# Both attentions of a two-layer gated kernel rewritten: mask added by TensorE, maxima read from PSUM, split sums, outputs scaled instead of weights

## The chip, the cores and the metric

The kernel runs on one core of a Trainium2 chip. The metric is device time in microseconds: the time of one execution on that core, as a median over runs. The engines are TensorE (PE, with PEld for its weight loads), VectorE (DVE), ScalarE (ACT), GpSimd (POOL) and SyncE (SP, which here only issues DMAs).

## What is computed

The input x is 4 batches of 512 rows of 256 numbers. Two layers follow, each an attention over 64 context rows per batch and a feed-forward part, each added to x after scaling by tanh of a gate:

```
x = x + tanh(g_xattn[0]) * sigmoid_attention(layernorm(x), ctx, ctx)     # 16 heads of 16, no softmax
x = x + tanh(g_ffn[0])   * experts(layernorm(x))                         # 8 experts, the best one per row, three matmuls, gelu
x = x + tanh(g_xattn[1]) * softmax_attention(layernorm(x), ctx, ctx, mask)
x = x + tanh(g_ffn[1])   * ffn(layernorm(x))                             # best of 2 experts, and a shared one, relu

# softmax attention, per batch and head
scores = einsum(q, k) / sqrt(16);  scores = where(mask == 0, -1e9, scores)
out = softmax(scores) @ v;         out @ Wo + bo
```

## The kernel before

Everything stays in one program of four stages, each a block in which every engine has its own list of instructions and waits for the others by semaphores. x lies in SBUF as 16 tiles of 128 rows (4 per batch). Matmuls run in a rounded 32-bit format; to keep precision each operand is split into a rounded part (hi) and the rest (lo), and `mm3` issues three matmuls, hi x hi, hi x lo and lo x hi. So every operand costs a copy that rounds (usually on ScalarE) and a subtraction (on VectorE).

**Both attentions** are one function, `attention_phase`, with L = 0 (sigmoid) and L = 1 (`soft`). It first loads and splits the weights, projects the context to keys and values, and spreads the keys (`spread`, `spread_lo`): 16 copies, one for each head, each multiplied by a column of `head_rows` that is zero outside that head's rows, so that a full 128-row matmul gives the scores of single heads. `layernorm_stats` (lines 53 to 72) computes mean, variance and the inverse root by three Newton steps: 8 statistics instructions and 14 small ones on 128x4, all on VectorE; ScalarE then scales x (`norm_1` before the attention, `norm_2` after it, for the routing). `input_T` and `rows_T` transpose, `q_proj` and `project` are the two projections.

In the sigmoid attention one batch follows another. Scores come in pairs of heads (`attend`), two PSUM banks take turns, the results go through Sigmoid on ScalarE into `prob` and from there into the weighting with `vz`. `output_parts` on VectorE makes both hi and lo of the output from PSUM.

In the softmax attention the loop runs over 16 tiles (line 520 on VectorE, 744 on TensorE; `TICKS` 27 with the tail). For tile n: TensorE computes the scores of all heads (`scores`, 6 matmuls of 512 columns) into banks 6 and 7; VectorE clamps them with the mask into `sc` (line 527) and takes the maxima of 16 heads (533); GpSimd subtracts the maxima (207); ScalarE takes exp (355); VectorE sums and inverts (538, 539); GpSimd multiplies by the inverse (211); TensorE transposes the weights (672), ScalarE copies them (361). After 4 tiles TensorE weights the values (`weighted`), and in later ticks come the projection, with two more matmuls for its bias, `residual_batch`, `norm_2` and the logits for the routing. The scores of the next tile wait for the clamp (`cl_ok`) alone. Each engine's list is written out by hand, tick by tick, and an engine does nothing out of its order.

**The experts** (`experts_phase`) sort rows by expert into slots of 256 rows; for every slot two hidden layers (8 and 4 groups of 128 units) and an output layer. Each hidden group is accumulated in PSUM bank 2 or 3 (`2 + m % 2`), read by ScalarE (gelu) into a buffer of two, and split by VectorE. The first slot of an expert also splits that expert's weights. **The last FFN** (`last_ffn_phase`) is built in the same way with relu, 8 groups a unit, with units for the shared expert and slots for the routed ones; its weights are streamed in during its first two units. A group's matmuls wait for the activation two groups back:

```
pe.wait_ge(gelu_ok, s * BL + m + 1)
last = mm3(nc, ps[:, 2 + m % 2, 0:SLOT], w1_hi[:, m, c], w1_lo[:, m, c], gT_hi[:, c], gT_lo[:, c], ...)
```

## Time and profile before

| | us |
|---|---|
| median of 3 runs (lowest, highest) | 901.43 (899.49, 903.12) |
| the profiled execution | 901.64 |
| its span | 900.2 |

| stage | from, to (us of the span) |
|---|---|
| sigmoid attention | 0 to 139.2 |
| routing and experts | 139.2 to 463.7 |
| softmax attention | 463.7 to 660.1 |
| routing and last FFN | 660.1 to 900.2 |

All rows are of one profiled execution. A row of the timeline gives start, duration (of one instruction, or from the first to the last of several), engine, line, operation, output and inputs, shapes and count; what stands in brackets is the idle time of that engine before it and what ended it. Matmuls are pipelined: their durations overlap, and what a matmul costs in a row of many is the distance between two starts.

### The profile page before, as it was taken

To read this page: it belongs to the slowest core of one execution; us is meant where nothing else is said; L and a number is where in the kernel's file an instruction comes from. 1 tells how busy PE (TensorE), PEld (TensorE's weight loads), DVE (VectorE), ACT (ScalarE), POOL (GpSimd) and SP (SyncE) were. 2 spreads that over 40 slices of the span, in tenths; PEclk is the share of its full clock that TensorE was granted. 3 is DMA by queue.
4 is the path that set the end of the run, shared out by engine and by line. 5 is a ranking of instruction groups with operands and counts; after the bars stand their busy time and mean duration, and the time that the engine had idled before them with its cause. 6 is when DMAs were issued, how large, how long until landed. Compare 5 with 4: busy or idle time off the path is not lost. (4 is left out here: it accounts for less than half of the span.)

```text
span 900.2 us, 14857 instructions
## 1 busy us (share of the span) xinstructions
PE 695.8 (77%) x4920; PEld 632.5 (70%) x4921; DVE 534.0 (59%) x1357; ACT 338.4 (38%) x586; POOL 175.2 (19%) x209
## 2 busy tenths in 40 slices
PE   4577851287899988999833567786648899999998
PEld 3456531287899988999822345565647799999997
DVE  4666434075754477544818888884357655565556
ACT  4534431053532265323524344433224333333331
POOL 1000004400001000100021376552026011012500
PEclk9589985598999999999966687887559999999999
DMA  8910004442530135410012000000037110111202
GB/s 289 416 78 1 1 0 168 179 137 104 191 100 23 35 108 189 150 39 26 17 47 70 23 24 1 0 1 1 1 110 223 50 47 27 44 47 47 82 1 93
DMA packets 20930, 71.79 MB, mean 80 GB/s; under 512 B 4097, under 2 KB 8450, under 8 KB 16802
## 3 DMA queue, kind: packets, MB, share of 16 engines
q1 hardware_dynamic: 13730, 49.76, 15.5%
q0 software_dynamic: 7168, 21.63, 8.1%
q8 instruction: 16, 0.26, 0.1%
q14 instruction: 16, 0.13, 0.0%
HBM read 44.65 MB, written 26.74 MB: 79 GB/s over the span
## 5 line engine op out<-in xcount | busy, mean ns | idle before, releaser
L1024 ACT ACTIVATE e_h<-psum,e_be 128x256 f32<-128x256 f32 x144 | 67.7, 474 | 154.0 <-PE psum L50 150.8
L48 PE MATMUL psum<-e_h_hi,e_w_hi 128*128 128x256 f32 x384 | 110.3, 287 | 5.4 <-DVE e_w_lo L1091 4.7
L1296 ACT ACTIVATE f_h<-psum,f_b 128x256 f32<-128x256 f32 x136 | 63.8, 473 | 125.3 <-PE psum L50 118.9
L49 PE MATMUL psum<-e_h_lo,e_w_hi 128*128 128x256 f32 x384 | 107.9, 281 | 0.0
L50 PE MATMUL psum<-e_h_hi,e_w_lo 128*128 128x256 f32 x384 | 107.8, 281 | 0.0
L1083 DVE CAST e_h_hi<-e_h 128x256 fp32r<-128x256 f32 x144 | 43.4, 301 | 92.9 <-ACT e_h L1024 90.5
L48 PE MATMUL psum<-f_w_hi,f_h_hi 128*128 128x256 f32 x272 | 78.1, 287 | 3.2 <-DVE f_h_lo L1349 3.1
L48 PEld LDWEIGHTS psum<-e_h_hi,e_w_hi 128*128 128x128 f32 x384 | 72.3, 188 | 8.9 <-DVE e_w_lo L1091 8.1
L50 PE MATMUL psum<-f_w_hi,f_h_lo 128*128 128x256 f32 x272 | 76.7, 282 | 0.0
L49 PE MATMUL psum<-f_w_lo,f_h_hi 128*128 128x256 f32 x272 | 76.6, 282 | 0.0
L49 PEld LDWEIGHTS psum<-e_h_lo,e_w_hi 128*128 128x128 f32 x384 | 72.4, 189 | 0.0
L50 PEld LDWEIGHTS psum<-e_h_hi,e_w_lo 128*128 128x128 f32 x384 | 72.4, 189 | 0.0
L48 PE MATMUL psum<-e_gT_hi,e_w_hi 128*128 128x256 f32 x192 | 60.2, 314 | 15.2 <-issue 7.5
L1085 DVE TENSOR_TENSOR e_h_lo<-e_h,e_h_hi 128x256 fp32r<-128x256 f32 x144 | 61.2, 425 | 4.9
L1349 DVE TENSOR_TENSOR f_h_lo<-f_h,f_h_hi 128x256 fp32r<-128x256 f32 x136 | 57.9, 426 | 4.7
L49 PE MATMUL psum<-e_gT_lo,e_w_hi 128*128 128x256 f32 x192 | 55.9, 291 | 0.0
L50 PE MATMUL psum<-e_gT_hi,e_w_lo 128*128 128x256 f32 x192 | 55.7, 290 | 0.0
L48 PEld LDWEIGHTS psum<-f_w_hi,f_h_hi 128*128 128x128 f32 x272 | 51.2, 188 | 4.0 <-DVE f_h_lo L1349 4.0
L48 PEld LDWEIGHTS psum<-e_gT_hi,e_w_hi 128*128 128x128 f32 x192 | 38.1, 199 | 19.1 <-issue 16.6
L49 PEld LDWEIGHTS psum<-f_w_lo,f_h_hi 128*128 128x128 f32 x272 | 51.4, 189 | 0.0
L50 PEld LDWEIGHTS psum<-f_w_hi,f_h_lo 128*128 128x128 f32 x272 | 51.2, 188 | 0.0
L1347 DVE CAST f_h_hi<-f_h 128x256 fp32r<-128x256 f32 x136 | 40.3, 297 | 15.2 <-ACT f_h L1296 12.5
(288 smaller groups left out, 1942.5 us busy)
## 6 DMA issues: line engine op xcount, KB each, us to landing
e_w_raw<-in_W SPq DMA_DIRECT2D x18, 1024.0 KB, 5.6
xs<-zeros SPq DMA_DIRECT2D x6, 1024.0 KB, 8.9
ys<-zeros SPq DMA_DIRECT2D x6, 1024.0 KB, 13.5
w_raw<-in_fw SPq DMA_DIRECT2D x12, 512.0 KB, 4.1
ys<-e_yo POOLq DMA_DIRECT2D x14, 256.0 KB, 2.8
e_xg<-xs POOLq DMA_DIRECT2D x13, 256.0 KB, 3.3
e_w_raw<-in_W SPq DMA_DIRECT2D x6, 512.0 KB, 8.0
ys<-x_norm POOLq DMA_DIRECT2D x10, 256.0 KB, 2.5
```

Of the source, the lines that this page charges most:

```text
L48: nc.tensor.matmul(out, wh, xh, start=start, stop=False)
L49: nc.tensor.matmul(out, wh, xl, start=False, stop=False)
L50: return nc.tensor.matmul(out, wl, xh, start=False, stop=stop)
L1024: nc.scalar.activation(h32[:, m % 2], ps[:, 2 + m % 2, 0:SLOT], ACT.Gelu, bias=be[:, m:m + 1]).then_inc(gelu_ok, 1)
L1083: nc.vector.tensor_copy(h_hi[:, m], h32[:, m % 2]).then_inc(hh_ok, 1)
L1085: nc.vector.tensor_tensor(h_lo[:, m], h32[:, m % 2], f32(h_hi[:, m]), ALU.subtract).then_inc(hl_ok, 1)
L1296: nc.scalar.activation(h32[:, m % 2], ps[:, 2 + m % 2, 0:SLOT], ACT.Relu, bias=b1[:, f * MH + m:f * MH + m + 1]).then_inc(relu_ok, 1)
L1347: nc.vector.tensor_copy(h_hi[:, m], h32[:, m % 2]).then_inc(hh_ok, 1)
L1349: nc.vector.tensor_tensor(h_lo[:, m], h32[:, m % 2], f32(h_hi[:, m]), ALU.subtract).then_inc(hl_ok, 1)
```

## The change

The two attentions become two functions.

In both, `layernorm_stats` is gone: VectorE does the statistics and two small operations, and GpSimd the Newton steps (`normalise`), 15 dependent operations on 128x4 for each of 8 norms. In the sigmoid attention GpSimd also scales x; ScalarE takes over the hi part of the output; the keys are spread by 8 operations over 32 rows each, into tiles that GpSimd has zeroed; TensorE's order within a batch is new; the zeros for the scratch memory in HBM are made after the first norm; its semaphores are cleared in the next stage.

In the softmax attention the mask becomes a summand (`off`, 0 or -2^100), added by one more matmul per bank with an identity; VectorE takes the maxima straight from PSUM and subtracts them from PSUM into `sc`; GpSimd halves the 64 weights of a head three times by adding and VectorE sums the last 8; the weights are transposed as exp left them, and the inverse sums, transposed and spread over rows by TensorE (`weights_T`, `weights_rows`), scale the output of the weighting. The output bias is added to x by GpSimd. The scores of the next tile wait for the subtraction (`sub_ok`). The loop has 24 ticks. The first gathers and the load of the next stage's weights are placed differently.

In both FFNs the ring of PSUM banks and buffers for hidden groups grows from 2 to 4 (banks 2, 3, 6, 7), and the row products move to bank 1. Some scratch tiles of the routing reuse others.

```diff
+HIDDEN_BANKS = (2, 3, 6, 7)
+def normalise(nc, pool, mv, half, tmp, rstd, shift, step, count):
...
+    link(nc.gpsimd.tensor_scalar(half, mv[:, :, 1], EPS, -0.5, ALU.add, ALU.mult))
     for _ in range(3):
-        link(nc.vector.tensor_tensor(tmp, rstd, rstd, ALU.mult))
-        link(nc.vector.tensor_tensor(tmp, tmp, half, ALU.mult))
-        link(nc.vector.scalar_tensor_tensor(out=rstd, in0=tmp, scalar=1.5, in1=rstd, op0=ALU.add, op1=ALU.mult))
+        link(nc.gpsimd.tensor_tensor(tmp, rstd, rstd, ALU.mult))
+        link(nc.gpsimd.tensor_tensor(tmp, tmp, half, ALU.mult))
+        link(nc.gpsimd.tensor_scalar(tmp, tmp, 1.5, None, ALU.add))
+        link(nc.gpsimd.tensor_tensor(rstd, tmp, rstd, ALU.mult))
+    link(nc.gpsimd.tensor_tensor(shift, mv[:, :, 0], rstd, ALU.mult))
+    return nc.gpsimd.tensor_scalar(shift, shift, -1.0, None, ALU.mult), count
...
+def sigmoid_attention(nc, k, io):
+    NORMS = [(0, 0), (1, 0), (2, 0), (0, 1), (3, 0), (1, 1), (2, 1), (3, 1)]
...
+            def normalised(q, b, out, done):
+                for i in range(TB):
+                    last = nc.gpsimd.tensor_scalar(out[:, i, :], k["x"][:, b * TB + i, :], ln_rstd[:, q, i:i + 1], ln_shift[:, q, i:i + 1],
+                                                   ALU.mult, ALU.add)
+                last.then_inc(done, 1)
...
+            for s in range(B + 1):
+                if s < B:
+                    scores(s, range(0, 2))
+                if s + 1 < B:
+                    q_proj(s + 1)
+                if s < B:
+                    scores(s, range(2, 5))
+                    weighted(s, 0)
+                    scores(s, range(5, PAIRS))
+                if s >= 1:
+                    rows_T(s - 1)
+                if s < B:
+                    weighted(s, 1)
+                if s + 2 < B:
+                    input_T(s + 2)
+                if s >= 1:
+                    logits(s - 1)
+                if s < B:
+                    pe.wait_ge(ql_ok, min(s + 2, B))
+                    if s >= 1:
+                        pe.wait_ge(lg_ok, s)
+                    project(s)
...
+def softmax_attention(nc, k, io):
...
+            def denominators(n):
+                pool.wait_ge(p_ok, n + 1)
+                h = KEYS // 2
+                nc.gpsimd.tensor_tensor(half[:], sc[:, n % 3, :, 0:h], sc[:, n % 3, :, h:], ALU.add).then_inc(half_ok, 1)
+                pool.wait_ge(half_ok, 2 * n + 1)
+                nc.gpsimd.tensor_tensor(half[:, :, 0:h // 2], half[:, :, 0:h // 2], half[:, :, h // 2:], ALU.add).then_inc(half_ok, 1)
+                pool.wait_ge(half_ok, 2 * n + 2)
...
+                nc.gpsimd.tensor_tensor(part[:, n % 2], half[:, :, 0:h // 4], half[:, :, h // 4:h // 2], ALU.add).then_inc(sum_ok, 1)
...
+            def shifted(n):
+                dve.wait_ge(s_done, n + 1)
+                s = ps[:, 6:8, :].rearrange("p c (h n) -> p (c h) n", h=HPC)
+                nc.vector.tensor_reduce(top[:], s, AX.X, ALU.max).then_inc(mx_ok, 1)
+                dve.wait_ge(mx_ok, n + 1)
+                if n >= 3:
+                    dve.wait_ge(pt_done, n - 2)
+                    dve.wait_ge(sum_ok, n - 2)
+                nc.vector.tensor_tensor(sc[:, n % 3], s, top[:, :, None].to_broadcast([P, HEADS, KEYS]), ALU.subtract).then_inc(sub_ok, 1)
...
+            def output_scaled(b):
+                dve.wait_ge(pv_done, b + 1)
+                dve.wait_ge(rc_ok, b + 1)
...
+                nc.vector.tensor_tensor(o32, ps[:, 2:4, :], rdb, ALU.mult).then_inc(os_ok, 1)
...
             def scores(n):
...
                 if n:
-                    pe.wait_ge(cl_ok, n)
+                    pe.wait_ge(sub_ok, n)
                 t = slice(i * P, (i + 1) * P)
                 for c in range(C):
-                    last = mm3(nc, ps[:, 6 + c, :], qT_hi[:, b % 2, c, t], qT_lo[:, b % 2, c, t],
-                               kz_hi[:, b, c, :], kz_lo[:, b, c, :], True, True)
+                    mm3(nc, ps[:, 6 + c, :], qT_hi[:, b % 2, c, t], qT_lo[:, b % 2, c, t], kz_hi[:, b, c, :], kz_lo[:, b, c, :], True, False)
+                    last = nc.tensor.matmul(ps[:, 6 + c, :], ident_r[:], off[:, i, None, :].to_broadcast([P, HPC, KEYS]),
+                                            start=False, stop=True)
...
+            def weights_rows(b):
+                pe.wait_ge(rt_ok, b + 1)
+                for c in range(C):
+                    last = nc.tensor.matmul(ps[:, 4 + c, :], sel[:, c * P:(c + 1) * P], rdT, start=True, stop=True)
+                last.then_inc(rb_done, 1)
...
+            for n in range(TICKS):
+                b, r = divmod(n, TB)
+                if r == 1 and 0 <= b - 1 < B:
+                    weights_rows(b - 1)
+                if 1 <= n < NT + 1:
+                    probs_T(n - 1)
+                if n + 1 < NT and r < TB - 1:
+                    scores(n + 1)
+                if r == 0:
+                    if b + 1 < B:
+                        input_T(b + 1)
+                    if 0 <= b - 1 < B:
+                        weights_T(b - 1)
+                        weighted(b - 1)
+                if r == 2:
+                    if b + 1 < B:
+                        q_proj(b + 1)
+                    if 0 <= b - 2 < B:
+                        rows_T(b - 2)
+                if r == 3:
                     if n + 1 < NT:
                         scores(n + 1)
+                    if 0 <= b - 2 < B:
+                        logits(b - 2)
+                    if 0 <= b - 1 < B:
+                        project(b - 1)
...
-                        last = mm3(nc, ps[:, 2 + m % 2, 0:SLOT], w1_hi[:, m, c], w1_lo[:, m, c], gT_hi[:, c], gT_lo[:, c], c == 0, c == C - 1)
+                        last = mm3(nc, ps[:, HIDDEN_BANKS[m % RING], 0:SLOT], w1_hi[:, m, c], w1_lo[:, m, c], gT_hi[:, c], gT_lo[:, c], c == 0, c == C - 1)
```

In the excerpts `normalised` and `denominators` are in GpSimd's list, `shifted` and `output_scaled` in VectorE's, and `scores`, `weights_rows` and the loops over `s` and `n` in TensorE's.

## Rows read from the trace of the kernel before

**Rows 1.** Profile page: busy us and share by engine; TensorE's busy tenths in 40 slices.
```profile
PE 695.8 (77%) x4920; PEld 632.5 (70%) x4921; DVE 534.0 (59%) x1357; ACT 338.4 (38%) x586; POOL 175.2 (19%) x209
...
PE   4577851287899988999833567786648899999998
```
**Rows 2.** Busy time by stretch: from:to, length, engines (instructions), clock, DMA share, GB/s.
```profile
0.00:139.20 139.20, 92.96 (x468) 69.27 (x469) 73.12 (x250) 59.24 (x102) 4.25 (x15) 0.84 0.33 127
62.10:86.20 24.10, 19.00 (x111) 13.71 (x110) 16.12 (x59) 11.35 (x19) 0.00 (x0) 0.98 0.00 1
463.70:660.10 196.40, 125.70 (x660) 100.55 (x660) 136.75 (x309) 76.96 (x108) 79.26 (x50) 0.74 0.06 18
500.00:557.40 57.40, 35.87 (x160) 25.65 (x160) 47.04 (x86) 26.79 (x34) 36.68 (x23) 0.78 0.07 19
```
**Rows 3.** Timeline of VectorE, softmax attention, and one reduction of the experts' routing.
```profile
500.06 1.22 DVE L527 SCALAR_TENSOR_TENSOR sc<-psum,cap 128x1024 f32<-128x1024 f32 x1
...
515.04 1.21 DVE L538 TENSOR_REDUCE den<-sc 128x16 f32<-128x1024 f32 x1
...
605.65 1.23 DVE L527 SCALAR_TENSOR_TENSOR sc<-psum,cap 128x1024 f32<-128x1024 f32 x1 [1.02 <-PE psum L50]
606.90 1.22 DVE L533 TENSOR_REDUCE top<-sc 128x16 f32<-128x1024 f32 x1
...
140.41 0.29 DVE L851 TENSOR_REDUCE e_top<-lg 128x16 f32<-128x128 f32 x1 [1.38 <-POOL e_inside L828]
```
**Rows 4.** Timeline of a norm at the end of the sigmoid attention, VectorE then ScalarE.
```profile
129.62 0.16 DVE L72 SCALAR_TENSOR_TENSOR ln_shift<-ln_mv,ln_rstd 128x4 f32<-128x4 f32 x1
...
129.82 2.07 ACT L296 ACTIVATE x_norm<-x_res,ln_shift,ln_rstd 128x256 f32<-128x256 f32 x4 [10.13 <-DVE ln_shift L72]
```
**Rows 5.** Timeline of TensorE and ScalarE, a hidden layer of the last FFN.
```profile
740.67 0.38 PE L48 MATMUL psum<-f_gT_hi,f_w_hi 128*128 128x256 f32 x1
740.89 0.28 PE L49 MATMUL psum<-f_gT_lo,f_w_hi 128*128 128x256 f32 x1
...
742.22 0.38 PE L48 MATMUL psum<-f_gT_hi,f_w_hi 128*128 128x256 f32 x1
...
740.15 0.47 ACT L1296 ACTIVATE f_h<-psum,f_b 128x256 f32<-128x256 f32 x1 [0.36 <-PE psum L50]
```
**Rows 6.** Waits in the experts (160 to 456 us): us in total, times, longest.
```profile
PEld psum L48 <- DVE e_w_lo L1091: 8.1, 12, 1.0
```
**Rows 7.** GpSimd: timeline, and f_tick from the groups by line.
```profile
1.94 0.19 POOL L223 TENSOR_SCALAR_AFFINE_SELECT head_rows<-head_rows 128x8 f32<-128x8 f32 x1
2.20 0.19 POOL L226 TENSOR_SCALAR_AFFINE_SELECT head_rows<-head_rows 128x8 f32<-128x8 f32 x1
...
463.98 0.95 POOL L201 MEMSET vz<- 128x1024 f32 x1
...
523.24 1.91 POOL L211 TENSOR_TENSOR sc<-sc,rden 128x1024 f32<-128x1024 f32 x1
...
L1279 POOL TENSOR_TENSOR f_tick<-f_tick 128x1 f32<-128x1 f32 x1 | 0.4, 407 | 2.0 <-DMA ys<-x_norm 2.0
```
**Rows 8.** Timeline of TensorE: scores at two clocks, transposition, weighting, logits.
```profile
541.39 0.63 PE L49 MATMUL psum<-kz_lo,qT_hi 128*128 128x512 f32 x1
541.82 0.63 PE L50 MATMUL psum<-kz_hi,qT_lo 128*128 128x512 f32 x1
...
526.61 0.40 PE L50 MATMUL psum<-kz_hi,qT_lo 128*128 128x512 f32 x1
526.84 0.39 PE L48 MATMUL psum<-kz_hi,qT_hi 128*128 128x512 f32 x1
...
83.30 1.95 PE L633 MATMUL psum<-rw,xrT 128*128 128x8 f32 x16 [0.58 <-DVE x_res L436]
...
569.04 1.93 PE L682 MATMUL psum<-pT,vz 128*32 128x512 f32 x16
```
**Rows 9.** Timeline of TensorE in the tail: first of the last 24 logits' matmuls.
```profile
654.58 0.34 PE L48 MATMUL psum<-rw_hi,xT_hi 128*128 128x2 f32 x1 [2.46 <-DVE xT_lo L403]
```

More of the change, by code:

```diff
@@ L300, in _, with spread @@
+            act.wait_ge(odd_ok, 1)
+            act.wait_ge(kT_ok, 1)
+            act.wait_ge(kz0, 2)
+            def spread(j):
+                for a in range(2):
+                    r = slice(2 * HD * j, 2 * HD * (j + 1))
+                    nc.scalar.activation(kz_hi[r, :, :, j, a, :].rearrange("p c b n -> p (c b) n"),
+                                         kT[r].rearrange("p c b n -> p (c b) n"), ACT.Copy, scale=odd[r, a:a + 1]).then_inc(kzh_ok, 1)
             spread(0)
-            if soft:
-                norm_1(0)
+            spread(1)
@@ L667, in probs_T @@
[L667 to L682 removed]
+                    if n >= 2:
+                        pe.wait_ge(p_ok, n - 1)
```

1274 lines of the change are left out of this document (714 added, 560 removed).

## The prediction

> **What bounds the kernel now.** I read the page for the share of each engine, then the stages (busy time in stretches cut where the names of the tiles change), and then, stage by stage, the instructions in order of time. Over the whole span no engine is at its limit: TensorE 77%, VectorE 59% [rows 1]. The stages differ, though. Sigmoid attention takes 139.2 us with TensorE busy for 93.0 of them; one batch in its middle takes 24.1 us. Softmax attention takes 196.4 us with VectorE at 70% (136.75 us) and TensorE at 64% (125.70) and a mean clock of 0.74 [rows 2]. In the two FFN stages between and behind them (slices 9 to 20 and from 31 on) TensorE is busy at 8 or 9 tenths, bar single slices [rows 1]; in the attentions work goes from engine to engine. The profiled execution took 901.64 us, its span 900.2 us, and the median of the runs is 901.43 us; I sum against 901.6 and what lies around the span (1.4 us) stays.
>
> The softmax stage has three parts. From 463.7 to the first clamp at 500.06 it sets up; the sixteen clamps run from 500.06 to 606.9, 106.8 us; then 53.2 us of tail run one thing after another [rows 3]. In the loop a tile costs VectorE a clamp, a maximum and a sum, 1.21 to 1.22 us each, and a reciprocal; each layer norm adds, after its statistics, 14 tiny operations of 0.16 us at 0.2 us from start to start [rows 3, 4].
>
> **Part 1: the FFN ring, 2 banks to 4.** Matmuls of 256 columns start 0.12 us apart (eleven such distances from 740.89 to 742.22), but at every second group of six the first takes 0.38 us instead of 0.28 and the next starts 0.22 us behind it: the group at 740.67 began just after the relu that began at 740.15 (0.47 us) had emptied its bank [rows 5]. Twelve matmuls take 1.54 us rather than 12 x 0.119 = 1.43, so 0.12 us with the start's own slip; three such places in each slot's first layer give 0.36 us. With four banks the bank has been free for a group's time. Executed slots: 12 in the experts, 17 units in the last FFN. All would give 29 x 0.36 = 10.4 us. But in the 6 first slots of experts TensorE's weight loads wait for e_w_lo, 12 times, 8.1 us [rows 6], so a gain there is mostly waited out; the first two units of the last FFN lie under the stream of weights, and in the last two VectorE adds gathered rows between hidden tiles and sets the pace. I count 6 + 13 = 19 slots, 19 x 0.36 = 7. Cover if I am wrong: none is needed, a bound of 0 and 10.4. The bank of the row products and the reused scratch tiles change no duration: **-7 us** (0 to -10.4).
>
> **Part 2: what a norm costs on GpSimd.** In both attentions VectorE keeps bn_stats, bn_aggr and two tiny operations (2.3 us of its time) and GpSimd does 15 dependent ones on 128x4. No such operation is in the trace. From below: an affine_select of 128x8 takes 0.19 us and its dependent successor starts 0.26 us after it; from above: the one tiny two-input operation, f_tick, takes 0.41 us, with the same 0.07 for the wait 0.48 [rows 7]. The operations of 1024 elements (memset 0.95 us with one stream, 1.91 with two inputs) scale with what they move and so leave little fixed time, so I take 0.33, nearer the lower row: 4.9 us a norm (3.9 to 7.2), where VectorE took 2.6. The sigmoid stage also moves the scaling of x, 4 x 128x256, there: between a quarter of the memset (0.24) and of the two-input operation (0.48) I take 0.4 each, 1.6 us, for 2.07 on ScalarE [rows 4, 7]. The page "GPSIMD Engine Reference" of the Trainium skill, section 4.1, speaks against this: it wants elementwise work on VectorE, GpSimd being about twice as slow; twice 2.6 us would be 5.2, as against my 4.9, and the sum 3 us worse.
>
> **Part 3: sigmoid attention.** What it gives: work of TensorE for a batch is scores 24 x 0.23 = 5.5, query projection 12 x 0.23 = 2.8, output projection 24 x 0.12 = 2.9, weighting 2.1, two transpositions 2.0 and logits 1.95, with the holes between them about 18 us where 24.1 pass [rows 2, 8]. The holes before (3 to 4 us ahead of each projection, while oT is split, and while ScalarE does xq) are covered by the new order, with transposition and logits behind the last weighting. What it costs: two norms in one iteration keep GpSimd for 2 x 6.5 us, and input_T(3) and all behind it in TensorE's queue (logits, projection) wait for the second. Followed through: scores begin at 30 (before 31.7), because the first norm ends at 15 + 1.6 under V's projection; the iterations then take 23, 22, 18 and 16 us (ends 53, 75, 93, 109.5), and the tail is statistics 2.3, norm 4.9 + 1.6, transposition 1.9, copy 1.0, logits 3.6 at the low clock: 125.8, to 139.0 before. Zeros are now filled 16 us later and their stores end near 53, well inside the stage. kz_hi and kz_lo are filled by GpSimd in the shadow of the loads; the spread goes from 16 to 8 operations but sits beside TensorE's projections. **-13 us**; five norms lie in series, so 3.9 us a norm gives -18 and 7.2 gives -2.
>
> **Part 4: softmax attention.** Per tile VectorE loses the clamp's max/min pass over SBUF only in name: maximum and subtraction both read PSUM now, 2 x 1.22; the sum shrinks from 1.21 to 0.29 (a 128x128 reduce into 16) [rows 3]; GpSimd's subtraction and scaling (1.91 each) [rows 7] become three adds of 512, 256, 128, some 1.9 us, off the path. But a new wait comes: the next scores wait on sub_ok, that is on maximum and subtraction both, where they waited on the clamp alone; and there are 8 matmuls for 6. The ring scores, maximum, subtraction costs 8 x 0.23 + 2.45 = 4.4 us a tile at 2.4 GHz and 6.0 at 1.2 GHz (0.43 apart) [rows 8].
> Walked through per batch at the high clock: batch 0 takes 25.0 us (statistics and add in tick 2, and scores of the next batch wait for q_lo, 1.9 us late); batch 1 29.3 (new: weights_T 0.5, weighted 1.9, broadcast of the reciprocals, 2 fp32 matmuls of 512, bounded by weighted's 1.93 for 8 in four column groups, so 1.8, its copy 1.0, before output_scaled, with the next tile's maximum queued behind it on VectorE); batch 2 31.1 (residual waits for the projection; norm ahead of denominators on GpSimd, which delays reciprocals); batch 3 to its last subtraction 26.2. Sum 111.6, to 106.8 before: +4.8. Before ran at a mean of 0.78 of the clock in the first half [rows 2]; TensorE will be busier, so I add 6 us, not the 25 of an all-slow loop (below).
> Setup: the gather starts 1.3 us earlier, but GpSimd makes vz, sel and the second gather before the first norm, 13.4 + 4.9; first scores end at 37.0 after the stage's start, first clamp before at 36.4: +0.6.
> Tail from the last subtraction: exp 1.1, transposition 1.0, copy 1.0, weights_T 1.0, weighted 1.9, broadcast 1.8, copy 1.0, scaling 1.2, hi 1.0, lo 1.2, projection 5.1 (low clock), residual 1.3, statistics 2.3, norm 4.9, scaling 2.1, transposition 1.9, hi 1.0, lo 1.2, logits 5.7 (before from 654.58 to the end of the stage) [rows 9], hops 0.9: 38.8, to 53.2 before, where the residual, norm and transposition of two batches followed one another: -14.4. The projections lose their two bias matmuls of 8 each, and GpSimd adds the bias to x in a slack of its own. The load of the next stage's weights now waits for ol_ok, 12 us into the tail, with 26 us left for its 4.3 us: nothing. **-3 us** (+12 to -13).
>
> **Sum**: 901.6 - 7 - 13 - 3 = 878.6; I say **878**.
>
> **The rivals.** (A) *Forecast*, 878, own range 866 to 892: 0.47. (B) *All of it at the favourable end*: 0.26 us a step, every slot gains, the loop at the high clock: -10.4, -18, and -3 - 4 - 6 = -13, so 860. For it: the affine_select rows, and a busier TensorE. Against: the tile ring is new and serial. 0.30. (C) *GpSimd's tiny operations bound it*, the slower side: nine norms lie on the path (5 and 4), each step of d us more costs 9 x 15 x d. The gain of 23.6 turns into a loss over 0.5% (4.5 us) at d = 0.21, so from 0.54 us a step; at 0.60 it is 878 + 36 = 914. For it: f_tick's 0.41 for a single element [rows 7]; against: that row lies below the point. 0.08. (D) *The clock*: TensorE waits 2.45 us in every tile of the ring; where before it waited 2.9 us for the clamp, the matmuls were 0.43 us apart again [rows 8]. All at 1.2 GHz: 16 x 8 x 0.20 = 25.6 us, 20 more than I added: 898. The page "TensorE: Matmul & The Clock Gate" of the Trainium skill, "HAM oscillation", says work broken by waits falls to the low clock again and again; it would make this the likely case. The rows show both levels in the same loop. 0.11, split 0.03 faster, 0.05 within 0.5%, 0.03 slower. (E) *The ring does nothing*, the 0.22 us being another cost of a bank change: 885, 0.04; against it, odd groups change banks without it.
>
> **Range and chances.** 852 to 899 leaves out C, the upper part of D and the lowest of B, 0.17 together. About 0.5% (4.5 us) is what a measurement of this kernel can tell from no change. Faster: A 0.47, B 0.30, E 0.04, D 0.03, together 0.84. Same: D's 0.05. Slower: C 0.08 and D 0.03, 0.11.
>
> **What would show it.** After: groups of six all 0.71 us apart in the FFN; sigmoid stage ending near 126, a batch at 18 to 22; GpSimd's 128x4 operations at 0.33 from start to start; the sixteen maxima over some 115 us; 39 us from the last subtraction to the next stage. It is wrong if a norm takes 7 us, if scores stay at 0.43 us apart, or if the softmax loop falls under 100 us, which would mean that waits I laid in series overlap.

## The result

The changed kernel takes 915.48 us (median of 10 runs, 911.75 to 921.09), the kernel before 901.59 us in the same measurement: a ratio of 1.0157, interval 1.013 to 1.0183. It is 14 us slower where 24 us faster was forecast (878, range 852 to 899). The profiled execution took 913.69 us, span 912.2.

The stages, by busy time in stretches of the changed kernel (columns as in [rows 2]): sigmoid attention, routing and experts, softmax attention, its loop from the first maximum to the last subtraction, its tail, last FFN.

```profile
0.00:131.90 131.90, 90.00 (x468) 68.06 (x469) 53.47 (x139) 46.54 (x70) 58.01 (x169) 0.87 0.34 134
131.90:452.50 320.60, 253.72 (x2070) 248.42 (x2070) 176.41 (x418) 120.86 (x217) 40.56 (x74) 0.92 0.31 104
452.50:673.70 221.20, 143.51 (x692) 112.97 (x692) 114.51 (x213) 83.20 (x116) 96.75 (x193) 0.75 0.06 17
489.90:615.60 125.70, 92.34 (x460) 69.27 (x460) 77.55 (x121) 54.12 (x66) 58.44 (x109) 0.85 0.00 1
615.60:673.70 58.10, 33.77 (x168) 29.32 (x168) 14.39 (x34) 10.95 (x16) 8.60 (x33) 0.65 0.06 18
673.70:912.20 238.50, 215.34 (x1722) 211.99 (x1722) 143.65 (x382) 81.42 (x159) 49.51 (x70) 0.95 0.23 73
```

| stage | before | forecast | after |
|---|---|---|---|
| sigmoid attention | 139.2 | -13 | 131.9 (-7.3) |
| routing and experts | 324.5 | ring: -7 | 320.6 (-3.9) |
| last FFN | 240.1 | with both FFNs | 238.5 (-1.6) |
| softmax: setup to first tile | 36.4 | +0.6 | 37.4 (+1.0) |
| softmax: sixteen tiles | 106.8 | +10.8 | 125.7 (+18.9) |
| softmax: tail | 53.2 | -14.4 | 58.1 (+4.9) |

So 24.8 us come into the softmax stage and 12.8 go elsewhere, 12.0 in all. VectorE is relieved as meant: 114.51 us busy in the softmax stage, where it was 136.75 [rows 2]. TensorE took over as the busiest engine of that stage, 143.51 for 125.70. In the loop its busy time went from 75.3 to 92.3 us while its idle time hardly changed (31.6 and 33.4 us): relief for an engine was no relief for the loop.

### The profile page after: what moved, and what is told of

Same layout as the page of the kernel before. It is cut to its first block and busy times, and to the rows that moved or that the text cites. A ratio compares the mean times of both kernels' runs of the same rounds, so it can differ in the third digit from the quotient of the medians.

```text
span 912.2 us, 15124 instructions
## 1 busy us (share of the span) xinstructions
PE 702.6 (77%) x4952; PEld 641.4 (70%) x4953; DVE 488.0 (54%) x1150; ACT 332.0 (36%) x562; POOL 244.8 (27%) x506
## 5 line engine op out<-in xcount | busy, mean ns | idle before, releaser
L49 PE MATMUL psum<-f_w_hi,f_h_hi 128*128 128x256 f32 x272 | 80.9, 298 | 8.5 <-DVE f_h_lo L1632 8.2
L49 PE MATMUL psum<-e_gT_hi,e_w_hi 128*128 128x256 f32 x192 | 56.1, 292 | 15.5 <-issue 7.4
L49 PEld LDWEIGHTS psum<-f_w_hi,f_h_hi 128*128 128x128 f32 x272 | 53.1, 195 | 10.9 <-DVE f_h_lo L1632 10.8
L51 PE MATMUL psum<-e_gT_hi,e_w_lo 128*128 128x256 f32 x192 | 55.1, 287 | 0.0
L50 PEld LDWEIGHTS psum<-f_w_lo,f_h_hi 128*128 128x128 f32 x272 | 53.6, 197 | 0.0
L51 PEld LDWEIGHTS psum<-f_w_hi,f_h_lo 128*128 128x128 f32 x272 | 53.1, 195 | 0.0
## 6 DMA issues: line engine op xcount, KB each, us to landing
ys<-zeros SPq DMA_DIRECT2D x6, 1024.0 KB, 14.4
```

Source lines behind the costliest of these rows:

```text
L49: nc.tensor.matmul(out, wh, xh, start=start, stop=False)
L50: nc.tensor.matmul(out, wh, xl, start=False, stop=False)
L51: return nc.tensor.matmul(out, wl, xh, start=False, stop=stop)
```

## What the profile of the changed kernel shows

**GpSimd's small operations** take 0.20 to 0.23 us and start 0.28 to 0.31 apart; a norm's 15 steps take 4.2 us. The scaling of x, four tiles, follows. GpSimd's timeline, sigmoid attention:

```profile
121.24 0.20 POOL L65 TENSOR_TENSOR a_ln_tmp<-a_ln_tmp,a_ln_half 128x4 f32<-128x4 f32 x1
121.53 0.22 POOL L66 TENSOR_SCALAR a_ln_tmp<-a_ln_tmp 128x4 f32<-128x4 f32 x1
...
26.66 3.98 POOL L171 TENSOR_SCALAR a_xq<-x_res,a_ln_rstd,a_ln_shift 128x256 f32<-128x256 f32 x4
...
122.73 2.17 POOL L171 TENSOR_SCALAR x_norm<-x_res,a_ln_rstd,a_ln_shift 128x256 f32<-128x256 f32 x4
```

The scaling is 2.17 us at best and 3.98 at worst, where 1.6 was taken.

**In the softmax loop** the wait after each batch is the longest. The scores of tile 5 are issued by 525.07 and end at 525.46, and their maximum is taken at 532.84. Timeline of all engines:

```profile
525.07 0.39 PE L935 MATMUL psum<-s_off,s_ident_r 128*128 128x512 f32 x1
525.30 1.03 PE L909 MATMUL psum<-ident,s_xq 128*128 128x128 f32 x8
526.17 0.60 PE L962 MATMUL psum<-ident,s_rden 128*16 128x128 f32 x4
...
526.70 1.92 PE L955 MATMUL psum<-s_pT,s_vz 128*32 128x512 f32 x16
...
528.55 1.98 PE L968 MATMUL psum<-ctx_raw,s_sel 16*128 16x512 f32 x4
...
530.57 1.02 ACT L693 ACTIVATE w_raw<-psum 128x1024 f32<-128x1024 f32 x1 [1.76 <-PE psum L968]
...
531.70 1.23 DVE L811 TENSOR_TENSOR w_raw<-psum,w_raw 128x1024 f32<-128x1024 f32 x1 [2.98 <-ACT w_raw L693]
531.74 1.07 PE L946 MATMUL psum<-ident,s_sc 128*128 128x128 f32 x8 [1.21 <-ACT w_raw L693]
532.84 1.21 DVE L788 TENSOR_REDUCE s_top<-psum 128x16 f32<-128x1024 f32 x1
```

One chain runs through three engines (L962 transposes the reciprocals, L955 weights, L968 spreads, L693 copies, L811 scales) and the maximum standing behind it in VectorE's queue. It looks like the cause. Taking the maximum out of its shadow (experiment 3) moved nothing, and leaving the chain out (experiment 7) moved little.

**In the tail** TensorE meets the work of older batches first. Rows of TensorE's timeline with an idle time before them, and VectorE's last split of the output:

```profile
617.49 0.27 PE L49 MATMUL psum<-s_rw_hi,xT_hi 128*128 128x2 f32 x1 [2.76 <-DVE xT_lo L775]
621.58 0.55 PE L49 MATMUL psum<-s_w_hi,s_oT_hi 128*128 128x256 f32 x1 [0.35 <-DVE lg L827]
628.64 0.60 PE L962 MATMUL psum<-ident,s_rden 128*16 128x128 f32 x4 [1.11 <-ACT s_pT L680]
638.60 1.97 PE L990 MATMUL psum<-ident,x_norm 128*128 128x128 f32 x8 [5.59 <-ACT x_norm L647]
642.94 0.37 PE L49 MATMUL psum<-s_rw_hi,xT_hi 128*128 128x2 f32 x1 [2.37 <-DVE xT_lo L775]
648.58 0.55 PE L49 MATMUL psum<-s_w_hi,s_oT_hi 128*128 128x256 f32 x1 [0.35 <-DVE lg L827]
...
636.62 1.23 DVE L815 TENSOR_TENSOR s_oT_lo<-w_raw,s_oT_hi 128x1024 fp32r<-128x1024 f32 x1 [1.12 <-ACT s_oT_hi L699]
```

Logits of batch 1 (617.49) and projection of batch 2 (621.58, until 626.65) stand ahead of the transposition of the last tile, whose exp had ended at 616.8; that transposition starts at 626.49. Later the output of batch 3 is split at 637.85, and its projection starts at 648.58, behind transposition (638.60) and logits (642.94) of batch 2.

**In the FFNs** the ring does its work: every group of six starts 0.71 us behind the one before, also at the places that were 0.84 us [rows 5]. TensorE's timeline, first matmuls of three groups:

```profile
753.77 0.28 PE L49 MATMUL psum<-f_gT_hi,f_w_hi 128*128 128x256 f32 x1
...
754.48 0.28 PE L49 MATMUL psum<-f_gT_hi,f_w_hi 128*128 128x256 f32 x1
...
755.19 0.28 PE L49 MATMUL psum<-f_gT_hi,f_w_hi 128*128 128x256 f32 x1
```

## The experiments

Each was timed against the kernel before on the same chip; where two of them are compared, the difference of the ratios is multiplied by 901.6 us. "Lost at 1.2 GHz" is a sum over the matmul rows of a loop of the distance from start to start beyond that of the same matmul at 2.4 GHz (0.23 us for 512 columns, 0.12 for 256 [rows 5, 8]; eight transpositions, 1.03 us at the high clock, are counted too). By how rows beside waits are counted it moves by a microsecond or so.

A loop's length in a profile scatters as well. Experiments 1 and 4 leave the softmax loop as it is in the changed kernel, where it takes 125.7 us, and theirs take 128.4 and 128.2 us at a lower granted clock. A difference of 3 us between two loops says nothing by itself.

```profile
499.60:628.00 128.40, 97.43 (x460) 73.75 (x460) 77.22 (x121) 53.78 (x66) 58.43 (x108) 0.79 0.00 1
494.72:622.92 128.20, 96.06 (x460) 72.26 (x460) 77.57 (x121) 53.88 (x66) 58.64 (x109) 0.81 0.00 1
```

**1. The ring back at two banks.**

```diff
-HIDDEN_BANKS = (2, 3, 6, 7)
+HIDDEN_BANKS = (2, 3)
```

> The changed kernel with the ring of hidden groups back at 2 banks (2 and 3); the rest of the change stays. In the trace of the changed kernel a full unit of the last FFN takes 11.83 us where it took 12.25, and a slot of the experts whose weights are there 20.28 where it took 20.7; the experts' stage is 320.6 us against 324.5, the last FFN's 238.5 against 240.1, with the two streamed units 3.5 us longer (50.1 against 46.6). Theory 1 (the four banks give 0.42 us a unit, and the longer streamed part has nothing to do with them): 13 to 15 units and 12 slots at about 0.4, so 9 us more than the changed kernel, some 924 us (ratio to before about 1.025), the units at 12.25 again, the streamed part still near 50. Theory 2 (the wider ring itself lengthens the streamed part): only 5 us more, 920 us, and the streamed part back at 46 to 47.

927.93 us, ratio 1.0256 (1.0227 to 1.0285): 8.9 us more than the changed kernel. Theory 1 holds. The experts' stage is back at 324.5 us. From one slot of the experts to the next the four banks save 0.25 to 0.45 us, in the long ones, which split weights, too. The streamed part stays long with two banks as well: VectorE splits the third unit's first hidden tile 58.2 us after the stage's start, in the changed kernel at 59.4, in the kernel before at 55.1.

**2. The old softmax attention in the changed kernel.** `softmax_attention` is replaced by the old function with L = 1.

> The changed kernel with the softmax attention of the kernel before in place of the new one; sigmoid attention, ring of 4 and routing are those of the changed kernel. Theory (stages add): the softmax stage goes back from 221.2 to about 196.4 us and the rest keeps what it gained (sigmoid -7.3, experts -3.8, last FFN -1.6 to -5): 888 to 892 us, 1.0 to 1.5% faster than before. Rival (the gains of the other stages are differences from run to run or hang on the new softmax stage, through the time at which the weights of the next stage are loaded): at 898 us or above. My forecast had the new softmax stage at -3 us, by which this kernel would be 3 us slower than the changed one; that is already refuted if it comes out under 900.

891.91 us, 0.9889 (0.9862 to 0.9916). The theory holds, the stages add: the new softmax stage costs 24 us by itself (1.0157 - 0.9889), and the rest of the change is worth 10 us.

**3. Late scaling.**

```diff
-                if r == 1 and 0 <= b - 1 < B:
-                    output_scaled(b - 1)
                 if n < NT:
                     shifted(n)
+                if r == 1 and 0 <= b - 1 < B:
+                    output_scaled(b - 1)
...
```

Shown is VectorE's list; ScalarE likewise takes exp before the rounded copy of the output.

> The changed kernel, but in the tick behind each batch VectorE takes maximum and subtraction of the next tile before it scales the weighted output, and ScalarE takes exp before the rounded copy of that output. In the changed kernel the scores of that tile are done 7.4 us before VectorE takes their maximum (525.46 and 532.84), because the scaling ahead of it waits for weights_T, weighting, the spreading of the reciprocals and a copy. Theory (that queueing on VectorE holds the ring of scores): the next scores start when TensorE has passed the transposition at 532.8 instead of 535.4, so 2.4 us for each of three batches, 7 us in all: 908 us. Rival 1 (TensorE's own order, in which the next scores stand behind the spreading and the transposition, is what holds): not more than 2 us, 913. Rival 2 (the output comes later and delays projection and everything behind it): 916 or more.

915.4 us, 1.0151: nothing. Tile 5 comes 4.2 us earlier (528.62 for 532.84), and the last subtraction ends at 615.5 as before. The distances from tile to tile only swap: 7.8 and 8.6 for 12.0 and 6.8 in one batch, 10.9 and 9.2 for 13.0 and 6.4 in the next, where VectorE then waits for the split of the output. The wait that looked worst was not what set the loop's length. By its time rival 1 holds (not more than 2 us); its mechanism, TensorE's own order, isn't shown by this run.

**4. The last projection ahead.**

```diff
+                    if b - 1 == B - 1:
+                        project(b - 1)
                     if 0 <= b - 2 < B:
                         rows_T(b - 2)
...
-                    if 0 <= b - 1 < B:
+                    if 0 <= b - 1 < B - 1:
                         project(b - 1)
```

Shown is TensorE's order. The last projection also goes to banks 6 and 7, and VectorE takes its residual and statistics earlier.

> The changed kernel, but the last batch's projection is issued to banks 6 and 7, ahead of the transposition and the logits of the batch before, and VectorE adds its residual and takes its statistics ahead of that batch's xT_lo. In the changed kernel oT_lo of the last batch was ready at 637.85 and its projection began at 648.58. Theory (the tail is longer than forecast because TensorE does older work first): the projection starts at once, the last transposition then waits for the logits before it, 2.6 us; tail 58.1 to about 48, 905 us. Rival (the older batch's norm, transposition and logits are themselves what ends last, and only swap places): less than 3 us, 912 or more.

907.09 us, 1.005 (1.0028 to 1.0072), 9.6 us less than the changed kernel, as the theory has it. TensorE's timeline: projection at 645.29, right behind the split that ended at 645.24, and only then the logits of batch 2.

```profile
645.29 0.58 PE L49 MATMUL psum<-s_w_hi,s_oT_hi 128*128 128x256 f32 x1 [4.89 <-DVE s_oT_lo L815]
655.20 0.27 PE L49 MATMUL psum<-s_rw_hi,xT_hi 128*128 128x2 f32 x1 [4.03 <-DVE xT_lo L775]
660.38 1.97 PE L997 MATMUL psum<-ident,x_norm 128*128 128x128 f32 x8 [0.97 <-ACT x_norm L647]
```

**5 and 6. All orders of the loop, then the tail as well.** In the loop VectorE scales late and copies the logits a tick later. TensorE takes the scores of tick 2 before the transposition, and the query projection a tick earlier:

```diff
+                if n + 1 < NT and r == 2:
+                    scores(n + 1)
                 if 1 <= n < NT + 1:
                     probs_T(n - 1)
-                if n + 1 < NT and r < TB - 1:
+                if n + 1 < NT and r < 2:
                     scores(n + 1)
+                if r == 1 and b + 1 < B:
+                    q_proj(b + 1)
...
-                    if b + 1 < B:
-                        q_proj(b + 1)
```

> The changed kernel with the orders in the softmax loop rewritten, the operations unchanged: VectorE takes the next tile before it scales the weighted output (as in the run with late scaling), TensorE does the query projection one tick earlier, behind the scores of tick 1, and in tick 2 the scores ahead of the transposition, and VectorE copies the routing's logits one tick later, behind the next tile's subtraction. Late scaling alone came to 915: it brought tile 5 forward by 4.2 us and tile 8 by 3.6, and tile 12 only by 0.8. Theory 1 (there are three queueing delays a batch, and each hides the others: the scaling, the query projection with its two passes of 6.4 us between the scores of the third tile and the fourth's, and the logits copy that waits for 24 small matmuls, 2.7 us): with all three gone 4 us a batch for q and 2.7 for two batches beside the 2.4 x 3, in all 12 to 18 us: 898 to 904. Theory 2 (the ring scores, maximum, subtraction itself and the lower clock bound the loop, not queueing): less than 5 us, 911 or more.

928.29 us, 1.0299 (1.0261 to 1.0337): 13 us *more*. Both theories fall (the second by its mechanism: order does matter, to the worse). The loop grew from 125.7 to 135.8 us. VectorE's waits in that loop (us in total, times, longest):

```profile
DVE s_top L788 <- PE psum L939: 20.1, 6, 3.9
DVE xT_lo L775 <- ACT xT_hi L661: 12.8, 3, 5.8
DVE s_den L799 <- POOL s_part L604: 11.1, 5, 4.0
```

It waits 11.1 us for GpSimd's sums of the tile before, where it waited 1.2 us in the changed kernel:

```profile
DVE s_den L799 <- POOL s_part L604: 1.2, 1, 1.2
```

> The loop orders as above, and the tail rewritten: after the last subtraction TensorE transposes and weights the last tile before it projects batch 2, the last projection goes to banks 6 and 7, the last transposition to 4 and 5, and the logits of batches 2 and 3 come last. Theory: the tail, which was forecast at 38.8 us and measured 58.1 (and about 10 less with the projection alone moved), is a matter of order: last subtraction to next stage 42 to 44 us, and with the loop's gain 885 to 892 in all, under the kernel before. Rival: the older batch's residual, norm and logits set the end whatever the order: tail at 48 as in the run with the projection moved, 893 to 899.

916.55 us, 1.0155 (1.012 to 1.019): 13 us less than experiment 5, and the loop keeps its loss. From the last subtraction to the next stage's first reduction it is 50.1 us, for 63.0 in experiment 5. The changed kernel has 59.2 by this measure and experiment 4 has 48.3, so against the changed kernel the rewritten tail gives 9 us, no more than the one projection moved. 885 to 892 was wrong, since it rested on the loop's gain, and 42 to 44 us for the tail was wrong too: the rival (a tail of 48) is nearer.

**7. The reciprocals not applied.**

```diff
-                nc.vector.tensor_tensor(o32, ps[:, 2:4, :], rdb, ALU.mult).then_inc(os_ok, 1)
+                nc.vector.tensor_scalar(o32, ps[:, 2:4, :], 0.05, None, ALU.mult).then_inc(os_ok, 1)
...
```

> The changed kernel with the reciprocals of the sums left out of the output: weights_T, its copy, the spreading over rows and its copy are not done, and the weighted values are multiplied by a constant (so the output isn't normalised, and rows may be routed to another number of slots in the last FFN; only the softmax stage is to be read). Theory (scaling outputs instead of weights costs on the path: after each batch the next tile's maximum waits for it): in the changed kernel the distance between the maxima of the first two tiles after a batch is 12.0 to 13.0 us; without the chain it is 7 to 8, and the sixteen maxima go from 125.6 us to 108 to 112; the tail is 3.5 us shorter. Rival (other work of the batch, weighting and transpositions, holds them as long): the loop stays over 120.

The kernel leaves out the normalisation, and there is one profile of it and no timed comparison. The loop is 122.9 us, 2.7 less, hardly more than the scatter; the rival holds. The distances that should have fallen to 7 or 8 us are 9.0, 13.2 and 11.7, for 12.0, 13.0 and 12.6. VectorE's timeline in one of the places where the chain had been: it now waits for GpSimd, whose sum stands behind the Newton steps of a norm.

```profile
569.81 0.29 DVE L795 TENSOR_REDUCE s_den<-s_part 128x16 f32<-128x128 f32 x1 [3.01 <-POOL s_part L604]
```

**8. Copy first.**

```diff
-                nc.vector.tensor_reduce(top[:], s, AX.X, ALU.max).then_inc(mx_ok, 1)
+                nc.vector.tensor_copy(sc[:, n % 3], s).then_inc(cp_ok, 1)
...
+                nc.vector.tensor_reduce(top[:], sc[:, n % 3], AX.X, ALU.max).then_inc(mx_ok, 1)
...
-                    pe.wait_ge(sub_ok, n)
+                    pe.wait_ge(cp_ok, n)
```

> The changed kernel, but VectorE first copies the scores from PSUM to sc, and takes maximum and subtraction there; the next scores wait for the copy, as they waited for the clamp before the change. So three passes of 1.22 us a tile instead of two, and the scores are held for one instead of two. Theory (the new wait on the subtraction, my rival of a ring of 4.4 us, sets the loop): TensorE's ten waits for the subtraction, 1.3 to 2.7 us each, 18.8 us in all, shrink by 1.2 us each: 12 us less, 903. Rival (the loop is bound by the order of VectorE's queue and by its work, where maximum and subtraction from PSUM save a pass): 16 passes of 1.22 more, of which most lands on the path: 915 to 930.

919.96 us, 1.0192 (1.0157 to 1.0227), 3 us more, within what the intervals leave open. The theory (903) falls: the wait on the subtraction is not what made the loop long. VectorE is busy 20 us longer in the loop (16 x 1.22) and about 3 of them show. Either the earlier release of the scores gave some back or VectorE had that much room; which one isn't shown.

**9 and 10. The Newton steps back on VectorE,** in the changed kernel and in the kernel of experiment 6.

> The changed kernel with the Newton steps of the softmax attention's eight norms back on VectorE (11 small operations at 0.2 us, 2.2 us a norm, against 15 on GpSimd at 0.28, 4.3 us in all). In the changed kernel VectorE waits only 1.2 us for GpSimd's sums in the loop. Theory (GpSimd's steps cost only where a norm lies alone on the path): setup 2 us less, tail 2 us less, loop the same or some us longer for the 11 us that VectorE does more: 910 to 915. Rival (GpSimd, held by norms of 4.3 us, delays the sums and through them all else in the loop): loop 5 us shorter or more, 905 or less. Other rival (VectorE bounds the loop): 918 or more.

920.08 us, 1.0223 (1.02 to 1.0246), 6 us more: setup 1.3 and tail 2.0 us shorter, as expected, but the loop 133.6 us, 8 longer, as much as VectorE is busier there (85.4 us for 77.6). The rival that VectorE bounds the loop gave the time (918 or more). GpSimd's steps cost the loop less, though not nothing (the wait shown in experiment 7). Of the parts of the change in this loop that were taken out one by one, this is the only one that proved worth its move, by 8 us, or 5 by the slower profiles of the same loop.

> All orders rewritten (loop and tail, the kernel that took 916.5), and the Newton steps on VectorE. With the loop's order rewritten alone the loop grew from 125.6 to 135.9 us; VectorE waited 11.1 us in 5 places for GpSimd's sum of the tile before, which stood behind a norm's steps on GpSimd or behind exp on ScalarE. Theory (GpSimd's steps are what turned that order into a loss): the loop falls by 8 us or more, to 128 or less, and the tail by 2: 905 to 907. Rival (the loss has another cause, such as the transposition of the second tile standing behind the third's scores, and the lower clock that follows waits, 22.3 us lost to 15.1): at most 3 us less, 913 or more.

918.92 us, 1.0194 (1.0173 to 1.0215), 3.5 us more than experiment 6: the loop is at 140.3 us, not under 128, though VectorE's wait for GpSimd's sums fell from 11.1 to 3.9 us. GpSimd's steps were not what made the new order a loss. That order stays unexplained beyond the waits listed in experiment 5.

**11. The mask part alone, in the kernel before.**

```diff
+                    last = nc.tensor.matmul(ps[:, 6 + c, :], ident_r[:], off[:, i, None, :].to_broadcast([P, HPC, KEYS]),
+                                            start=False, stop=True)
...
-                    pe.wait_ge(cl_ok, n)
+                    pe.wait_ge(sub_ok, n)
```

> The kernel before with one part of the change alone: the mask is added by one more matmul per bank, VectorE takes maximum and subtraction from PSUM (GpSimd's subtraction and the clamp go), and the next scores wait for the subtraction. Sums, scaling of the weights and all orders stay. VectorE has as many passes a tile as before (3), TensorE two matmuls of 512 more, 32 in all. Theory (TensorE's additional work lies on the path in a loop that is a chain of waits, and the scores are held one pass longer): 32 x 0.23 = 7.4 us at the high clock, less GpSimd's subtraction of 1.9 us that goes from each tile's chain where transpositions waited for GpSimd (14.2 us in 6 waits): between -2 and +8 us, 902 to 909. Rival (the part is worth what it promises, GpSimd leaves the chain): 890 to 897. Other rival (the ring of scores sets the loop): 912 or more.

902.52 us, 1.0017 (1.0001 to 1.0033): 1.5 us more. Its loop is 109.3 us. So mask by TensorE, maxima and subtraction from PSUM, and the new wait with them cost next to nothing in a loop laid out as before: they are not the 18.9 us. The loop's granted clock was 0.91 in this profile, for 0.82 in the kernel before, so part of their cost may be hidden by a higher clock.

**12 and 14. The mask's matmuls left out, and issued twice.**

> The changed kernel without the mask: the two extra matmuls a tile are left out (the scores of masked keys stay in). From the kernel before to the changed one TensorE's busy time in the loop grew from 75.3 to 92.3 us and the loop from 106.9 to 125.7, so its idle time stayed at 32 to 33: Theory (the loop is a chain in which each microsecond that TensorE gets more is added): 32 matmuls at 0.23 to 0.43, 7.4 to 13.8 us less in the loop, 902 to 907. Rival (the matmuls hide in waits for VectorE): less than 3 us, 912 or more.

912.29 us, 1.0107 (1.0081 to 1.0133): 4.5 us less than the changed kernel, between theory and rival, with intervals that just touch. Its loop takes 124.3 us.

> The changed kernel with the mask's matmul issued twice per bank (the summand is 0 or -2^101 then, the result the same): 32 matmuls of 512 columns more. Leaving the mask's matmuls out took 1.3 us from the loop, though they take 32 x 0.23 = 7.4 us at 2.4 GHz; the loss to matmuls at 1.2 GHz, summed over the loop's rows, went from 15.1 to 20.5 us meanwhile. Theory (TensorE's work in this loop pays for itself in part by the granted clock): 32 more cost less than 7.4 us, the loss at 1.2 GHz falls below 15, and the mean clock in the loop rises from 0.85: loop 126 to 130. Rival (each further matmul costs its own time, and the missing gain was chance): loop 133 or more, 921 or more.

927.78 us, 1.0286 (1.0249 to 1.0323): 11.6 us more, the rival, with the loop at 133.6 us. 32 matmuls of 512 columns cost 4.5 us in one direction and 11.6 in the other, around the 7.4 that 0.23 us each would be. That the clock gives something back isn't shown: the loss at 1.2 GHz was 15.1, 18.5 and 20.0 us in three profiles of this same loop (the changed kernel, experiments 4 and 1), so the 20.5 and 17.9 of these two prove nothing.

**13. All new operations in the old layout over ticks.** TensorE's loop:

```diff
-                if 1 <= n < NT + 1:
-                    probs_T(n - 1)
+                if 2 <= n < NT + 2:
+                    probs_T(n - 2)
...
-                if r == 0:
...
-                        weights_T(b - 1)
-                        weighted(b - 1)
+                if r == 2 and 0 <= b - 1 < B:
+                    weighted(b - 1)
+                    weights_T(b - 1)
+                    if n + 1 < NT:
+                        scores(n + 1)
+                    weights_rows(b - 1)
```

> The changed kernel with all its operations, but the softmax loop's work is laid out over ticks as in the kernel before: exp and sums one tick behind the subtraction, transpositions two ticks behind, weighting in tick 2 after a batch, scaling in tick 3, projection four ticks later, 27 ticks. Open so far: the loop grew from 106.8 to 125.6 us, and neither the mask's matmuls (1.3 us in the loop when left out), nor the reciprocals' chain (2.7), nor the wait on the subtraction (nothing when replaced by a copy), nor GpSimd's Newton steps (8 us longer with them on VectorE), nor the queueing on VectorE alone (0) accounts for it. Theory (depth: the new loop does each tile's exp, transposition and copy and each batch's output within one tick, so that every engine meets its input late and waits in its queue): loop at 108 to 113 us, as where the mask part alone was put into the kernel before (109.3), tail 48 to 54: 893 to 901. Rival (the operations themselves: spreading the reciprocals, GpSimd's three additions and Newton steps in one queue): the loop stays at 120 or more, 908 or more.

896.64 us, 0.9949 (0.9927 to 0.9972): 18.8 us less than the changed kernel, and faster than the kernel before. The theory's numbers come out (loop 107.0, a little better than the 108 expected). Busy time by stretch, its loop:

```profile
490.30:597.30 107.00, 82.20 (x438) 61.09 (x436) 74.69 (x117) 46.87 (x58) 57.81 (x106) 0.90 0.00 1
```

107.0 us where the shallow layout takes 125.7 with the same operations, and the granted clock is 0.90 for 0.85. Lost at 1.2 GHz are 9.1 us, where three profiles of the shallow loop lost 15.1 to 20.0. By that sum 6 to 11 us of the difference are the clock and the other 10 to 13 are waits. The operations are ruled out as the cause. What is not separated is the distance in ticks from the order in each engine's queue: both changed in one edit, in the lists of all four engines, together with some waits for free buffers. TensorE's timeline at a batch's end:

```profile
525.60 1.92 PE L957 MATMUL psum<-s_pT,s_vz 128*32 128x512 f32 x16 [0.51 <-ACT s_pT L680]
...
527.45 0.60 PE L964 MATMUL psum<-ident,s_rden 128*16 128x128 f32 x4
...
529.53 0.40 PE L937 MATMUL psum<-s_off,s_ident_r 128*128 128x512 f32 x1
529.85 1.98 PE L970 MATMUL psum<-ctx_raw,s_sel 16*128 16x512 f32 x4
```

The next scores (their last matmul at 529.53) stand between transposing the reciprocals and spreading them, so ScalarE's copy is hidden, and the scaling comes a tick later.

**15. The deep layout with the tail written out.**

> The kernel with the softmax loop in the old layout over ticks (896.6, loop 107.0, tail 58.6), and its tail written out: behind the last subtraction TensorE transposes, weights and spreads the last tile first, then projects batches 2 and 3, the last one to banks 6 and 7, the last transposition goes to banks 4 and 5, and the logits come last. Walked through from the rows of the tail: last subtraction, exp and sums 6 us, weighting and spreading 5, copy, scaling and splitting 5, projections 10 at the low clock, residual and statistics 4, norm 4.5, x scaling 2, transposition 2, hi and lo 2, logits 5: 45 us, 14 less: 883, 2% faster than the kernel before and faster than the changed kernel with the old softmax attention (0.989). Rival: the older batch's residual, norm and logits fill the tail in any order: 52 or more, 890.

888.51 us, 0.987 (0.9837 to 0.9904): the fastest of all, 7 us under experiment 13 and 26 under the changed kernel, and not to be told from experiment 2 (0.9889). Last subtraction to next stage: 50.9 us where it was 58.6. 14 us less were expected and 8 came, between theory (45 us of tail) and rival (52 or more); what ends last in that tail isn't shown.

## Why the prediction was wrong, point by point

**The ring** (-7): mechanism right, size too small. A full unit of the last FFN takes 11.83 us for 12.25, 0.42 and not 0.36, and experiment 1 gives 8.9 us. The step that failed is the count of 19 slots: the six first slots, which were set at nothing because of their waits for e_w_lo [rows 6], gained too (the experts' stage went from 324.5 to 320.6 us, which is 12 x 0.33). The profile of the last FFN shows only 1.6 us since its first two units, under the stream of weights, took 3.5 us longer than in the profile before. It is that earlier profile which stands apart: in experiment 11, whose FFN is that of the kernel before, VectorE splits the third unit's first hidden tile 60.4 us after the stage's start, in the changed kernel at 59.4, and at 55.1 only there.

**A norm on GpSimd** (4.9 us): 4.2 measured. Section 4.1 of "GPSIMD Engine Reference" in the Trainium skill speaks against the move, GpSimd being about twice as slow. By duration the trace agrees in direction, 4.2 us for 2.6, which is 1.6 times. By what the move is worth it doesn't, since the way back cost 8 us in the loop (experiment 9).

**Sigmoid attention** (-13): -7.3 in the profile, and on average -5.3 over the 15 profiles with this stage, in which the next stage's first operation started between 132.1 and 137.4 us (139.3 before). The first batch went as walked (scores at 31.7 for 30, the next at 54.0 for 53), and the tail too (16.4 us for the 16.3 between 109.5 and 125.8; the tail's own items, as listed, add up to 15.3, a slip of 1 us that the result doesn't punish). The second iteration failed, 26.5 us for 22: TensorE waits 3.92 us for x scaled by GpSimd, and takes the logits and the projection behind it at the low clock. Scaling was estimated at 0.4 us a tile and takes 0.54 to 1.0. By timing, experiment 2 gives 10.0 us for this stage and the ring together (7.6 to 12.4 by its interval) and experiment 1 gives 8.9 for the ring, so the stage's own gain may be smaller than the profiles show; that stays open.

```profile
70.17 1.97 PE L385 MATMUL psum<-ident,a_xq 128*128 128x128 f32 x8 [3.92 <-POOL a_xq L171]
71.93 3.42 PE L431 MATMUL psum<-a_rw,a_xrT 128*128 128x8 f32 x16
```

**The softmax loop** (+4.8 and +6 for the clock). The walk at the high clock gave 111.6 us. Measured are 125.6 with 15.1 lost at 1.2 GHz, so 110.5 without, and 108 to 110 in experiments 1 and 4: the walk was right to 1 to 3 us. Two steps failed. First, it was set beside a measured 106.8 in which the same kind of loss was contained, 12 to 14 us by the same sum (13.7 is taken here); at the high clock the loop before is some 93.1 us, and the forecast should have read +18.5, not +4.8 and a guess of 6. That alone turns the forecast for the loop from 117.6 to about 125. Second, the meaning of the walk was missed: 18 us more with VectorE 11 us less busy is a sign that something is laid out badly, and the change of TICKS from 27 to 24 was read as a shorter tail alone. Experiment 13 shows that the layout was what cost it.

**The tail** (-14.4): +4.9. The step that failed is the sum of single operations of the last batch, 38.8 us, with nothing of TensorE's queue between them. The rows above show 9.0 us of older work ahead of the last tile's transposition (617.49 to 626.49) and 10.7 ahead of the last projection. Together they are 19.7 where 19.3 are missing, but that they add up so is not shown: the older work has to be done somewhere in the tail in any order. Against the changed kernel's 59.2 us to the next stage's first reduction, experiment 4 has 48.3 and experiment 6, with both pieces moved, 50.1. So order alone gave 9 to 11 us back, and what holds the other 8 to 10 stays open.

**Rivals.** None was what happened. C (tiny operations of 0.54 us) was off: 0.28. D had the lower clock right as a danger: scores were issued 0.43 us apart in about half of the tiles, not in all. It is not the cause of the growth, since 15.1 us were lost and 12 to 14 were lost before too. By "HAM oscillation" in "TensorE: Matmul & The Clock Gate" of the Trainium skill this was the likely case, and the trace agrees in that the loop falls to the low clock again and again. The missing rival was the plain one: the new layout of the queues makes loop and tail longer.

The misses add up: loop 8.0, tail 19.3, setup 0.4, sigmoid 5.7, ring 1.5, in all 34.9, and 878.6 + 34.9 = 913.5 for 913.69. They are differences of two profiles, so each can be off by the scatter named above.

## What to carry to other kernels

Before costing operations in a loop written tick by tick, compare how many ticks lie between a tile's steps before and after: here the layout that this number describes was worth 19 us, and the loop with every operation of the change in it took 107.0 us for 106.8. A walk at full clock may stand beside a measured stretch only with that stretch's own loss at the low clock taken off first. A tail is summed from each engine's queue with the older work in it. A wait that looks worst in the trace is worth an experiment before a story: removing it moved nothing. And one profile is one draw: before a difference of a few microseconds in a stage is explained, look at the same stage in other profiles.

## What was not expected of the hardware

GpSimd's operations on 128x4 take 0.20 us and follow each other at 0.28, not 0.33; the lower row, its dependent selects of 128x8 0.26 us apart [rows 7], was the better guide. And one and the same stage is granted another clock from one execution to the next. The sigmoid stage has the same instructions in the changed kernel above (0.87, 131.9 us) and in experiment 14:

```profile
0.00:136.90 136.90, 96.23 (x468) 73.41 (x469) 53.77 (x139) 46.53 (x70) 58.01 (x169) 0.82 0.34 129
```

On one chip too, experiment 3 has 0.88 and 132.1 us, experiment 1 has 0.82 and 137.1. So 5 us of this stage can differ between two profiles for no reason in its code, and a smaller difference between stages counts only where timed runs bear it out.
